# Attention with a mixture of experts on one core: the q and k projections of four batches moved ahead, and top-k operations issued one at a time

## Chip, core and metric

The kernel runs on one NeuronCore of one Trainium2 chip. The metric is the device time of one execution in microseconds. Engines are named as in the profile: PE (TensorE), DVE (VectorE), ACT (ScalarE), POOL (GpSimd), SP (the queue that issues most transfers).

## What is computed

The input is 16 rows (batches) of 512 tokens of 128 values. Two branches start from the same layer norm and are added to the input. Cut to what matters:

```python
xn = layernorm(x)                                   # (16, 512, 128)
q, k, v = split(xn @ Wqkv + bqkv)                   # 16 heads of 8
q, k = q*cos + rot(q)*sin, k*cos + rot(k)*sin       # cos and sin are the same table here
att  = softmax(q @ k.T / sqrt(8)) @ v @ Wout + bout
# experts: each of 16 experts takes its 32 best tokens of every batch
probs = softmax((silu(xn @ rw1) @ rw2).T)           # (16 batches, 16 experts, 512)
weights, idx = top_k(probs, 32); weights /= weights.sum()
y = (silu(xn[idx] @ w1) * (xn[idx] @ w2)) @ w3      # 256 hidden
out = x + att + scatter_add(y * weights, idx)
```

## The kernel before

Every engine runs one hand-written program over the same **steps**, from -12 to 255 (`LEAD` is 12, 16 steps to a batch). In a step PE makes four score tiles for the maxima, of the tiles 12 steps further on (L558, `score_for_max`), four score tiles for the exponentials (L575), and multiplies the four tiles of two steps ago by v (L587). DVE takes the maximum of each score tile (L919), ACT the exponential of each (L833). The score tiles of each kind rotate over three PSUM banks, so PE waits for DVE or ACT three tiles back. All engines are in order and meet only through semaphores; an engine can run ahead until it must wait.

The maxima of half a batch (a **chunk**) are transposed (task "c"), negated by ACT and DVE (L766, L924) and moved by SP into two extra rows of `q_stack` (L381, `move_cmax`). The exponentials of a chunk need them.

One **task** can be attached to each step. It runs on PE at the end of that step in the only remaining PSUM bank, `misc`, and what ACT, DVE, POOL and SP do with it follows in the next step. A table written by `schedule()` holds them: "l" (router logits of four batches), "q", "k", "v" of a batch, "c", "o" (output projection), "route" (the turned indices and weights of top-k), per expert "xe" (gathered tokens turned), "gate0", "value0", "gate1", "value1", "y0", "y1", and "n" at the end. Expert tasks are spread evenly over the steps from `FFN_FROM` to `FFN_TO` that have no other task.

What follows a q and k task:

- POOL first cuts x of the batch into two parts (`cut_x`, L1102 and L1104) in a single buffer, which the q task waits for and which is only rewritten once the k task before is done.
- ACT saves q and k (L713).
- POOL multiplies them by the table and cuts each into three bf16 parts (`split_qk`, L1131 to L1144), two instructions to a step over the five steps after k. There is one `split` buffer. From the second pair of instructions on, it waits until the batch before has been stored.
- SP stores the parts (`store_parts`, six transfers, L349) and, one step later before the change, loads the stacks of the batch (`fill_stacks`, L362).

```python
elif k == 1:
    pool.wait_ge(split_step, SPLIT_STEPS * b + at - 1)
    pool.wait_ge(split_out[n], 3 * DMA * b)
```

Top-k runs on DVE over 128 pairs of batch and expert at a time, in two halves t: four rounds of `max` (L946), `max_index` (L949) and `match_replace` (L951), the last round without the third. A round of three stands at the end of a step, behind its four maxima, in the steps -3, -1, 1, 3 and 7, 9, 11, 13 (`TOP_AT`), and four small operations (`weights`) follow in 5 and 14. Task "route" is in step 16; then POOL gathers the tokens of experts 0 and 1 (`gather`, L1155) and cuts w (`cut_w`); "xe" of expert 0 is in step 22, POOL cuts its result (`cut_e`, L1109 and L1111), and "gate0" of step 23 waits for that. After "y1" POOL weighs the result (L1166) and adds it to the output by four indirect transfers (L1172); "o" ends in an addition (L1185) and an accumulating transfer (L1188), which each wait until all additions before have landed. The last batch reads the output back (L474) and adds its own part.

SP also copies x to the output in 16 pieces (L449), in the steps below 24 with step % 3 < 2, and loads the weights of experts 0 and 1 (L418, L419) in the steps 6 and 7.

Of the kernel before, what the change touches and what calls it, by code (L numbers as in the profile page):

```python
# [16 lines left out]
P = 128  # L17
HEADS = 16
HD = 8
CAP = 32  # L20
# [18 lines left out]
LAST = 16 * NB  # L39
ROUTE = 16  # L40
FFN_FROM = 22
FFN_TO = LAST - 8


def schedule():

    at = {-11: ("l", 0), -7: ("l", 1), -6: ("q", 2), -5: ("k", 2), -4: ("c", 0), -3: ("l", 2), -2: ("v", 1),
          1: ("l", 3), ROUTE: ("route", 0)}
    for b in range(1, NB):
        if b > 2:  # L50
            at[16 * (b - 2) + 1] = ("q", b)
            at[16 * (b - 2) + 2] = ("k", b)
        if b > 1:
            at[16 * (b - 1) + 3] = ("v", b)
        at[16 * b + 11] = ("o", b - 1)
    for g in range(3):
        at[LAST - 10 + 4 * g] = ("n", g)
    for chunk in range(1, 2 * NB):
        at[8 * chunk - 4] = ("c", chunk)
    experts = [("xe", 0)]  # L60
# [7 lines left out]
    assert len(at) == 4 * NB - 6 + 2 * NB + 8 + len(experts)  # L68
    return at
# [42 lines left out]
def attention_and_experts(nc, x, Wqkv, bqkv, Wout, bout, rw1, rw2, w1, w2, w3, table, fill, out):  # L112
# [9 lines left out]
    xn_rows = nc.dram_tensor("xn_rows", (B * S, D), F32).ap()  # L122
    stack_dram = nc.dram_tensor("stack_dram", (2, 2, 6, P, S), BF16).ap()
    o_dram = nc.dram_tensor("o_dram", (2, HEADS, HD + 1, S), F32).ap()
    rden_dram = nc.dram_tensor("rden_dram", (2, HEADS, S), F32).ap()

    with ExitStack() as ctx:
# [177 lines left out]
        def _(sp):  # L305
# [34 lines left out]
            def store_parts(b):  # L340

                if b >= 2:
                    sp.wait_ge(stacks_in[(b - 2) % SLOTS], 4 * DMA * ((b - 2) // SLOTS + 1))
                for n in range(2):
                    sp.wait_ge(split_step, SPLIT_STEPS * b + (5 * n + 5 if b == 0 else SPLIT_STEPS - 1 + n))
                    at = 0
                    for part, c in enumerate((3, 2, 1)):
                        src = split[:, n, 0:c] if n == 0 else split[:, n, part:part + 1].broadcast_to([P, c, S])
                        sp.dma_start(stack_dram[b % 2, n, at:at + c].rearrange("c q s -> q c s"), src  # L349
                                     ).then_inc(split_out[n], DMA)  # L350
                        at += c

            def fill_stacks(b):
# [4 lines left out]
                for first, end in ((0, HEADS_FIRST), (HEADS_FIRST, 8)) if b == 0 else ((0, 8),):  # L358
                    for n, stack in enumerate((q_stack, k_stack)):
                        sp.wait_ge(split_out[n], 3 * DMA * (b + 1))  # L360
                        for r in range(2):
                            sp.dma_start(  # L362
                                stack[HALF * r:HALF * r + SCORE_ROWS, slot, first:end],
                                stack_dram[b % 2, n].rearrange("c (d r a) s -> r (c d) a s", r=2, a=8)[r][:, first:end]
                            ).then_inc(stacks_in[slot] if end == 8 else head_in, DMA)
# [66 lines left out]
            for step in range(-LEAD, LAST):  # L432
# [14 lines left out]
                if 0 <= step < 24 and step % 3 < 2:  # L447
                    piece = rows[(2 * step + 2) // 3 * S:(2 * step + 5) // 3 * S]
                    sp.dma_start(out_rows[(2 * step + 2) // 3 * S:(2 * step + 5) // 3 * S], piece).then_inc(out_in, DMA)  # L449
                if step == FFN_FROM - 16 or step == FFN_FROM - 15:  # L450
                    load_weights(step - FFN_FROM + 16)
                if step < 0:
                    continue
                if at == 2 and b > 0:
                    store_oT(b - 1, (b - 1) % 2, 3)
                    load_den(b - 1, (b - 1) % 2)
                elif at == 6:
                    if b < B - 1:
# [250 lines left out]
        def _(act):  # L709
# [114 lines left out]
            for step in range(-LEAD, LAST):  # L824
                for j in range(4):
                    m = 4 * step + j
                    if m == 0:
                        after_all(act, xn_out, DMA * B // 4)
                    if step >= 0:
# [5 lines left out]
                    if j == 0:  # L835
                        for b in hidden_rows(step - 1):
                            router_tanh(b)
                    if j == 0:
# [7 lines left out]
                    if j == 2:  # L846
                        for t in range(2):
                            if step == TOP_AT[t][0] + 1:
                                router_exp(t)
                            elif step == TOP_AT[t][3] + 1:  # L850
                                router_top(t)
# [6 lines left out]
        def _(dve):  # L858
# [80 lines left out]

            def next_eight(t, r):  # L940

                if r == 0:
                    dve.wait_ge(lg_in[t], 8 * DMA)
                source = router if r == 0 else left
                top = vals[:, t, 8 * r:8 * r + 8]
                chain(nc.vector.max(top, source[:, t, :]))  # L946
                if r == 0:
                    chain(nc.vector.tensor_scalar(rmax[:, t:t + 1], vals[:, t, 0:1], -1.0, None, ALU.mult))
                chain(nc.vector.max_index(idx[:, t, 8 * r:8 * r + 8], top, source[:, t, :]))  # L949
                if r < CAP // 8 - 1:  # L950
                    chain(nc.vector.match_replace(left[:, t, :], top, source[:, t, :], -3.0e38))  # L951
# [78 lines left out]
            for step in range(-LEAD, LAST):  # L1030
                for j in range(4):
# [4 lines left out]
                    if j == 3 and step % 16 == 4 and step >= 16:  # L1036
                        invert_den(step // 16 - 1)
                    if j == 1:
                        for b in hidden_rows(step - 1):
                            hidden(b)  # L1040
                for t in range(2):
                    if step in TOP_AT[t][0:4]:
                        next_eight(t, TOP_AT[t].index(step))
                    elif step == TOP_AT[t][4]:
                        weights(t)
# [16 lines left out]
        def _(pool):  # L1062
# [171 lines left out]
ROUTE_AT = (0, TOP_STEPS + 4)  # L1234
TOP_AT = ((-3, -1, 1, 3, 5), (7, 9, 11, 13, 14))

# [28 lines left out]
```

## Time and profile before

| | |
|---|---|
| median of 3 runs | 874.88 us (871.86 to 878.07) |
| the profiled execution | 876.38 us, span 874.6 us |
| PE busy | 789.6 us, 90% of the span |
| DVE busy | 744.4 us, 85% |
| ACT busy | 690.4 us, 79% |
| POOL busy | 491.9 us, 56% |
| mean granted PE clock | 0.976 of full |

The span is the time between the first and the last instruction; the execution's own time is 1.8 us longer. Busy shares are means over stages with different limits, so the stages are read one by one in the rows below.

### The profile page before, as it was taken

How to read it: one execution, taken by the hardware profiler on the slowest of the kernel's cores; microseconds unless marked ns; L12 is line 12 of the kernel's file. 1: busy time of each engine (PE TensorE's matmuls, PEld its weight loads, DVE VectorE, ACT ScalarE, POOL GpSimd, SP SyncE). 2: the span in 40 equal slices, each digit the busy share in tenths (PEclk: the TensorE clock that was granted, in tenths of full speed). 3: DMA queues.
4: the chain of work that ended last, by engine and by line, in shares of the span. 5: the costliest groups of instructions: out<-in, count | busy, mean ns of one | idle time of the engine just before them, and what ended most of it. 6: DMA issues, size and time to landing. Idle time of an engine off the chain costs nothing.

```text
span 874.6 us, 15064 instructions
## 1 busy us (share of the span) xinstructions
PE 789.6 (90%) x5146; PEld 255.3 (29%) x5146; DVE 744.4 (85%) x1312; ACT 690.4 (79%) x1367; POOL 491.9 (56%) x490
## 2 busy tenths in 40 slices
PE   4697768799999999999999999999999999999987
PEld 2232112233232323232333232323232323233222
DVE  6697989698989898989898999898989898989921
ACT  2893757588888888888888888888888878888885
POOL 7832002826686657566757584766676667462431
PEclk9898889899999999999999999999999999999999
DMA  9981632542847455462829273454637284741222
GB/s 247 267 199 42 160 118 67 173 73 53 172 77 166 68 149 86 125 106 64 176 36 200 37 181 59 121 112 120 117 77 165 54 172 76 166 67 31 33 41 37
DMA packets 93582, 98.20 MB, mean 112 GB/s; under 512 B 16005, under 2 KB 82566, under 8 KB 90358
## 3 DMA queue, kind: packets, MB, share of 16 engines
q1 hardware_dynamic: 74322, 84.91, 39.2%
q0 software_dynamic: 19184, 12.33, 11.4%
q8 instruction: 41, 0.67, 0.3%
q14 instruction: 35, 0.29, 0.1%
HBM read 53.49 MB, written 46.86 MB: 115 GB/s over the span
## 4 chain that ended last, share of the span: by engine, by line
PE 69%; DVE 17%; ACT 7%; issue 3%; DMA 2%; SPq 1%; ACTq 0%
PE psum L587 23%; PE psum L558 18%; DVE mx L919 12%; PE psum L575 7%; PE psum L521 7%; PE psum L682 4%; ACT probsT L833 4%; PE psum L539 2%; DVE xT L1006 2%; PE psum L616 2%; PE psum L500 2%; ACT xT L816 1%; DMA q_stack<-cmax 1%; ACT oT L786 1%; DVE xt L1010 1%
## 5 line engine op out<-in xcount | busy, mean ns | idle before, releaser
L919 DVE TENSOR_REDUCE mx<-psum 128x1 f32<-128x512 f32 x1024 | 645.9, 681 | 73.5 <-PE psum L558 65.7
L833 ACT ACTIVATE probsT<-psum 128x512 f32<-128x512 f32 x1024 | 570.2, 601 | 147.4 <-PE psum L575 143.1
L558 PE MATMUL psum<-k_stack,q_stack 48*128 48x512 bf16 x1024 | 329.0, 389 | 30.3 <-DVE mx L919 23.8
L575 PE MATMUL psum<-q_stack,k_stack 50*128 50x512 bf16 x1024 | 323.3, 388 | 9.7 <-DVE late L867 3.7
L587 PE MATMUL psum<-probsT,v_ones 128*32 128x512 f32 x2048 | 276.6, 612 | 10.9 <-ACT oT L786 7.3
L558 PEld LDWEIGHTS psum<-k_stack,q_stack 48*128 48x128 bf16 x1024 | 70.0, 94 | 355.0 <-DVE mx L919 322.7
L1155 POOL DMA_INDIRECT lg<-xn_rows,idx_all x64 | 63.4, 991 | 92.1 <-DVE w_all L970 75.2
L1172 POOL DMA_INDIRECT out_dram<-xt,idx_all x64 | 101.1, 1580 | 19.3 <-issue 14.6
L575 PEld LDWEIGHTS psum<-q_stack,k_stack 50*128 50x128 bf16 x1024 | 67.0, 94 | 24.5 <-ACT probsT L833 14.8
L587 PEld LDWEIGHTS psum<-probsT,v_ones 128*32 128x32 f32 x2048 | 41.9, 108 | 97.9 <-issue 53.1
L521 PE MATMUL psum<-e_split,w_split 128*128 128x512 f32 x192 | 62.4, 433 | 7.6 <-issue 5.6
L1131 POOL TENSOR_TENSOR full<-raw,consts 128x512 f32<-128x512 f32 x30 | 40.0, 1394 | 45.4 <-ACT raw L713 45.4
L1185 POOL TENSOR_TENSOR late<-late,bout_bv 128x512 f32<-128x512 f32 x15 | 19.1, 1271 | 55.6 <-ACT late L791 35.1
L1166 POOL TENSOR_TENSOR xt<-xt,w_all 128x512 f32<-128x512 f32 x16 | 16.6, 1040 | 46.0 <-ACT xt L821 38.4
L521 PEld LDWEIGHTS psum<-e_split,w_split 128*128 128x128 f32 x192 | 31.4, 190 | 37.5 <-issue 18.9
L1180 POOL TENSOR_TENSOR late<-late 128x512 f32<-128x512 f32 x15 | 21.4, 1427 | 36.0 <-DMA late<-rden_dram 36.0
L786 ACT COPY oT<-psum 128x512 f32<-128x512 f32 x64 | 38.0, 593 | 1.2 <-PE psum L587 1.2
L682 PE MATMUL psum<-w_sb,xt 128*128 128x128 f32 x256 | 37.1, 288 | 0.0
L1144 POOL TENSOR_TENSOR split<-rest,split 128x512 bf16<-128x512 f32 x30 | 36.3, 1305 | 0.0
L1138 POOL TENSOR_TENSOR rest<-full,split 128x512 f32<-128x512 f32 x30 | 35.2, 1233 | 0.0
L682 PEld LDWEIGHTS psum<-w_sb,xt 128*128 128x128 f32 x256 | 31.0, 191 | 12.6 <-issue 11.1
L1006 DVE SCALAR_TENSOR_TENSOR xT<-xT,psum 128x512 f32<-128x512 f32 x32 | 22.0, 688 | 13.3 <-ACT xT L816 13.3
(122 smaller groups left out, 622.6 us busy)
## 6 DMA issues: line engine op xcount, KB each, us to landing
stack_dram<-split SPq DMA_DIRECT2D x32, 384.0 KB, 4.5
q_stack<-stack_dram SPq DMA_DIRECT2D x30, 384.0 KB, 6.7
k_stack<-stack_dram SPq DMA_DIRECT2D x30, 384.0 KB, 8.2
stack_dram<-split SPq DMA_DIRECT2D x32, 256.0 KB, 3.7
o_dram<-oT SPq DMA_DIRECT2D x240, 18.0 KB
stack_dram<-split SPq DMA_DIRECT2D x32, 128.0 KB, 4.2
out_dram<-in_L_attn_x_dram SPq DMA_DIRECT2D x16, 256.0 KB, 3.4
w<-in_L_ffn_w_dram SPq DMA_DIRECT2D x32, 128.0 KB
```

The costliest lines, as they stand in the source:

```text
L521: last = nc.tensor.matmul(misc, weights[w], values[:, x], start=(n == 0), stop=(n == 2))
L558: nc.tensor.matmul(psum[:, SM[n % 3], :], q_stack[rows, b % SLOTS, a, m * P:(m + 1) * P], k_stack[rows, b % SLOTS, a, :], start=True, stop ...
L575: nc.tensor.matmul(psum[:, ST[m % 3], :], k_stack[rows, b % SLOTS, a, i * P:(i + 1) * P], q_stack[rows, b % SLOTS, a, :], start=True, stop ...
L587: last = nc.tensor.matmul(psum[32 * j:32 * j + 32, PV, :], v_ones[:, b % 2, i, head(g, j)[2], :], probsT[:, 4 * (step % 3) + j, :], start= ...
L682: last = nc.tensor.matmul(misc[:, t * P:(t + 1) * P], hT[:, f, t * P:(t + 1) * P], w3_sb[:, b % 2, f, :], start=(f == 0), stop=(f == NF - 1))
L786: nc.scalar.copy(oT[:, g % 2], psum[:, PV, :]).then_inc(oT_made, 1)
L833: nc.scalar.activation(probsT[:, 4 * (step % 3) + j, :], psum[:, ST[m % 3], :], ACT.Exp, scale=SCALE).then_inc(exp_done, 1)
L919: nc.vector.tensor_reduce(mx[:, chunk % 2, at:at + 1], psum[:, SM[n % 3], :], AX_X, ALU.max).then_inc(max_done, 1)
L1006: nc.vector.scalar_tensor_tensor(gated, th, 1.0, misc, ALU.add, ALU.mult).then_inc(misc_free, 1)
L1131: op = nc.gpsimd.tensor_tensor(full[:, n], raw[:, n], emb, ALU.mult)
L1155: nc.gpsimd.indirect_dma_start(xg[:, b % 2, t, :], None, xn_rows, bass.IndirectOffsetOnAxis(ap=idx_all[:, b * T + t:b * T + t + 1], axis=0 ...
L1172: nc.gpsimd.indirect_dma_start(out_rows, bass.IndirectOffsetOnAxis(ap=idx_all[:, b * T + t:b * T + t + 1], axis=0), ys[:, t, :], None, com ...
```

## The change

- q and k of the batches 3, 4, 5 and 6 move from the steps 17/18, 33/34, 49/50 and 65/66 to 2/3, 6/7, 10/11 and 14/15. `cut_x` of 3 to 6 moves to the steps -2, 5, 9, 13. `store_parts` of 3 to 6 moves to SP's steps 9, 13, 17, 21; `fill_stacks` stays where it was. The stacks in DRAM have a place for every batch instead of two, and a wait for their reuse goes.
- "route" moves from 16 to 13, "xe" of expert 0 from 22 to 17. The other expert tasks are spread over the free steps from 19 instead of 22, and up to 249 instead of 247. So "gate0" of expert 0 is in step 21, and the last "y1" in step 248 instead of 245. `gather(1)` moves behind the first `cut_e`.
- The weights of experts 0 and 1 are loaded in the steps 3 and 4 instead of 6 and 7.
- Top-k operations stand singly behind maxima: of the first half three in the steps -4 to -2 and eight in the steps 1 to 4 (two in a step), eleven of the second in 6 to 11; `weights` in 5 and 12.
- From step 0 on, ACT's tanh and DVE's multiplication for the router come one exponential and one maximum earlier.
- POOL takes the `split_qk` work of the older batch first.

```diff
-ROUTE = 16
-FFN_FROM = 22
-FFN_TO = LAST - 8
+ROUTE = 13
+FIRST_XE = 17
+FFN_FROM = 19
+EARLY = {3: 2, 4: 6, 5: 10, 6: 14}
+FFN_TO = LAST - 6
+
+def q_step(b):
+    return EARLY.get(b, 16 * (b - 2) + 1)
...
-            at[16 * (b - 2) + 1] = ("q", b)
-            at[16 * (b - 2) + 2] = ("k", b)
+            first = q_step(b)
+            at[first], at[first + 1] = ("q", b), ("k", b)
...
-    stack_dram = nc.dram_tensor("stack_dram", (2, 2, 6, P, S), BF16).ap()
+    stack_dram = nc.dram_tensor("stack_dram", (B, 2, 6, P, S), BF16).ap()
...
-                if b >= 2:
-                    sp.wait_ge(stacks_in[(b - 2) % SLOTS], 4 * DMA * ((b - 2) // SLOTS + 1))
...
-                if step == FFN_FROM - 16 or step == FFN_FROM - 15:
-                    load_weights(step - FFN_FROM + 16)
+                if step == 3 or step == 4:
+                    load_weights(step - 3)
                 if step < 0:
                     continue
+                for row in range(3, B):
+                    if step == q_step(row) + 7:
+                        store_parts(row)
...
-                elif at == 8 and 2 < b + 2 < B:
-                    store_parts(b + 2)
...
-            def next_eight(t, r):
+            def top_k(t, n):
+                r, part = divmod(n, 3)
...
-                    if j == 1:
+                    if j == (1 if step < 0 else 0):
                         for b in hidden_rows(step - 1):
                             hidden(b)
+                    if (step, j) in TOP_AT:
+                        top_k(*TOP_AT[step, j])
...
-                for back in range(5):
+                for back in reversed(range(5)):
...
-                if at == 11 and 0 <= b < B - 3:
-                    cut_x(b + 3)
+                for row in range(3, B):
+                    if step == (-2 if row == 3 else q_step(row - 1) + 3 if row in EARLY else 16 * (row - 3) + 11):
+                        cut_x(row)
                 if name == "route":
                     gather(0)
                     cut_w(0)
-                    gather(1)
                 elif name == "xe":
                     cut_e(no)
-                    if 0 < no < E - 1:
+                    if no < E - 1:
                         gather(no + 1)
...
-TOP_AT = ((-3, -1, 1, 3, 5), (7, 9, 11, 13, 14))
+TOP_AT = {(n - 4, 2): (0, n) for n in range(3)}
+TOP_AT.update({(1 + n // 2, 1 + 2 * (n % 2)): (0, n + 3) for n in range(TOP_STEPS - 4)})
+TOP_AT.update({(6 + n // 2, 1 + 2 * (n % 2)): (1, n) for n in range(TOP_STEPS - 1)})
+EXP_AT = (-3, 7)
+WEIGHTS_AT = (5, 12)
```

## Rows read from the trace of the kernel before

**Rows 1.** Four stretches by engine: steps -4 to 0, 1 to 12, 13 to 23, 32 to 223.
```profile
core 0: us, PE busy (x) PEld busy (x) DVE busy (x) ACT busy (x) POOL busy (x), PEclk, DMA share, GB/s
61.75:86.11 24.36, 18.46 (x69) 7.37 (x71) 19.98 (x37) 10.79 (x22) 9.78 (x11) 0.85 0.23 65
86.11:131.72 45.61, 34.17 (x196) 6.48 (x192) 41.41 (x79) 28.86 (x58) 0.00 (x0) 0.84 0.50 134
131.72:172.63 40.91, 31.51 (x204) 8.82 (x202) 31.71 (x63) 27.61 (x55) 23.02 (x25) 0.92 0.36 112
197.53:774.48 576.95, 551.55 (x3786) 178.03 (x3784) 520.79 (x857) 485.83 (x955) 377.18 (x350) 1.00 0.53 112
```

**Rows 2.** The exponentials alone over 16 steps with 3 taskless steps, then with 2.
```profile
629.76:677.46 47.70, 35.54 (x65) 1.00 0.52 115
677.46:725.82 48.36, 35.78 (x66) 1.00 0.53 110
```

**Rows 3.** PE groups by line: the q and k tasks (three matmuls each).
```profile
L521 PE MATMUL psum<-x_split,wqk_split 128*128 128x512 f32 x84 | 27.5, 435 | 1.1 <-DVE w_all L970 0.6 <-DVE xT L1006 0.5
```

**Rows 4.** DVE in order of time: start, us, what; idle before it in brackets.
```profile
78.26 0.69 DVE L946 MAX8 vals<-left 128x8 f32<-128x512 f32 x1
79.85 0.68 DVE L951 MATCH_REPLACE8 left<-vals,left 128x512 f32<-128x512 f32 x1
80.56 1.29 DVE L919 TENSOR_REDUCE mx<-psum 128x1 f32<-128x512 f32 x2
...
86.11 1.29 DVE L919 TENSOR_REDUCE mx<-psum 128x1 f32<-128x512 f32 x2 [1.85 <-PE psum L558]
...
139.22 0.23 DVE L956 TENSOR_SCALAR xT<-idx,consts 128x32 f32<-128x32 uint32 x1
```

**Rows 5.** SP's queue and PE around the second chunk's maxima, in order of time.
```profile
94.35 4.00 SPq L349 DMA_DIRECT2D stack_dram<-split  x6
...
101.89 1.19 SPq L381 DMA_DIRECT2D q_stack<-cmax  x2
...
103.79 1.04 SPq L418 DMA_DIRECT2D w<-in_L_ffn_w_dram  x2
...
111.96 0.39 PE L575 MATMUL psum<-q_stack,k_stack 50*128 50x512 bf16 x2 [3.54 <-DMA q_stack<-cmax]
```

**Rows 6.** The third chunk's maxima on DVE, SP behind them, and SP at batch 3.
```profile
132.37 0.28 DVE L924 SCALAR_TENSOR_TENSOR cmax<-psum,cmax 32x128 bf16<-32x128 f32 x1
133.89 0.60 SPq L449 DMA_DIRECT2D out_dram<-in_L_attn_x_dram  x1
...
167.40 4.05 SPq L349 DMA_DIRECT2D stack_dram<-split  x6
...
173.91 0.77 SPq L362 DMA_DIRECT2D k_stack<-stack_dram  x2
```

**Rows 7.** Transfers of the stacks, from issue to landing.
```profile
DMA to landing us min/median/max: 2.1/4.8/10.4
```

**Rows 8.** POOL in order of time, steps 17 to 23.
```profile
147.37 1.25 POOL L1155 DMA_INDIRECT lg<-xn_rows,idx_all  x1 [75.16 <-DVE w_all L970]
...
152.41 0.62 POOL L1117 CAST w_split<-w 128x512 fp32r<-128x512 f32 x1
...
161.72 1.16 POOL L1135 CAST split<-full 128x512 bf16<-128x512 f32 x2
162.85 2.26 POOL L1138 TENSOR_TENSOR rest<-full,split 128x512 f32<-128x512 f32 x2
...
169.07 1.26 POOL L1111 TENSOR_TENSOR e_split<-late,e_split 128x512 fp32r<-128x512 f32 x1
```

**Rows 9.** PE and DVE at the first "gate0".
```profile
170.44 1.62 PE L521 MATMUL psum<-e_split,w_split 128*128 128x512 f32 x3 [5.62 <-issue]
...
172.63 0.69 DVE L919 TENSOR_REDUCE mx<-psum 128x1 f32<-128x512 f32 x1 [6.71 <-PE psum L558]
```

**Rows 10.** The end: POOL and SP in order of time.
```profile
847.81 1.54 POOL L1172 DMA_INDIRECT out_dram<-xt,idx_all  x1 [0.30 <-issue]
...
856.79 1.26 POOL L1185 TENSOR_TENSOR late<-late,bout_bv 128x512 f32<-128x512 f32 x1 [6.14 <-ACT late L791]
...
862.92 0.41 SPq L474 DMA_DIRECT2D late<-out_dram  x1
```

More of the change, by code:

```diff
@@ L39 @@
 LAST = 16 * NB
-ROUTE = 16
-FFN_FROM = 22
-FFN_TO = LAST - 8
+ROUTE = 13
[5 more added lines that the diff above has]
+    return EARLY.get(b, 16 * (b - 2) + 1)
 def schedule():
     at = {-11: ("l", 0), -7: ("l", 1), -6: ("q", 2), -5: ("k", 2), -4: ("c", 0), -3: ("l", 2), -2: ("v", 1),
-          1: ("l", 3), ROUTE: ("route", 0)}
+          1: ("l", 3), ROUTE: ("route", 0), FIRST_XE: ("xe", 0)}
     for b in range(1, NB):
         if b > 2:
-            at[16 * (b - 2) + 1] = ("q", b)
-            at[16 * (b - 2) + 2] = ("k", b)
+            first = q_step(b)
+            at[first], at[first + 1] = ("q", b), ("k", b)
         if b > 1:
@@ L59, in schedule @@
         at[8 * chunk - 4] = ("c", chunk)
-    experts = [("xe", 0)]
+    experts = []
     for e in range(16):
@@ L67, in schedule @@
         at[free[n * len(free) // len(experts)]] = task
-    assert len(at) == 4 * NB - 6 + 2 * NB + 8 + len(experts)
+    assert len(at) == 4 * NB - 6 + 2 * NB + 9 + len(experts)
     return at
@@ L348, in store_parts @@
                         src = split[:, n, 0:c] if n == 0 else split[:, n, part:part + 1].broadcast_to([P, c, S])
-                        sp.dma_start(stack_dram[b % 2, n, at:at + c].rearrange("c q s -> q c s"), src
+                        sp.dma_start(stack_dram[b, n, at:at + c].rearrange("c q s -> q c s"), src
                                      ).then_inc(split_out[n], DMA)
@@ L363, in fill_stacks @@
                                 stack[HALF * r:HALF * r + SCORE_ROWS, slot, first:end],
-                                stack_dram[b % 2, n].rearrange("c (d r a) s -> r (c d) a s", r=2, a=8)[r][:, first:end]
+                                stack_dram[b, n].rearrange("c (d r a) s -> r (c d) a s", r=2, a=8)[r][:, first:end]
                             ).then_inc(stacks_in[slot] if end == 8 else head_in, DMA)
@@ L828, in _ @@
                         after_all(act, xn_out, DMA * B // 4)
+                    if j == 0:
+                        for b in hidden_rows(step - 1):
+                            router_tanh(b)
                     if step >= 0:
@@ L834, in _ @@
                                              scale=SCALE).then_inc(exp_done, 1)
-                    if j == 0:
-                        for b in hidden_rows(step - 1):
-                            router_tanh(b)
                     if j == 0:
@@ L847, in _ @@
                         for t in range(2):
-                            if step == TOP_AT[t][0] + 1:
+                            if step == EXP_AT[t]:
                                 router_exp(t)
-                            elif step == TOP_AT[t][3] + 1:
+                            elif step == WEIGHTS_AT[t]:
                                 router_top(t)
@@ L938, in chain @@
                 dve.wait_ge(route_step, steps[0])
-            def next_eight(t, r):
-                if r == 0:
-                    dve.wait_ge(lg_in[t], 8 * DMA)
+            def top_k(t, n):
+                r, part = divmod(n, 3)
                 source = router if r == 0 else left
                 top = vals[:, t, 8 * r:8 * r + 8]
[L946 to L950, printed above, removed]
+                if part == 0:
+                    if r == 0:
+                        dve.wait_ge(lg_in[t], 8 * DMA)
+                    chain(nc.vector.max(top, source[:, t, :]))
+                    if r == 0:
+                        chain(nc.vector.tensor_scalar(rmax[:, t:t + 1], vals[:, t, 0:1], -1.0, None, ALU.mult))
+                elif part == 1:
+                    chain(nc.vector.max_index(idx[:, t, 8 * r:8 * r + 8], top, source[:, t, :]))
+                else:
                     chain(nc.vector.match_replace(left[:, t, :], top, source[:, t, :], -3.0e38))
@@ L1037, in _ @@
                         invert_den(step // 16 - 1)
-                    if j == 1:
+                    if j == (1 if step < 0 else 0):
                         for b in hidden_rows(step - 1):
                             hidden(b)
+                    if (step, j) in TOP_AT:
+                        top_k(*TOP_AT[step, j])
                 for t in range(2):
-                    if step in TOP_AT[t][0:4]:
-                        next_eight(t, TOP_AT[t].index(step))
-                    elif step == TOP_AT[t][4]:
+                    if step == WEIGHTS_AT[t]:
                         weights(t)
```

## The prediction

> **What bounds the kernel now.** I read it by stage, since the shares of the page mix them: first a table of stretches, then within the early ones DVE, SP and POOL in order of time. In steps 32 to 223 a batch of 16 steps takes 48.1 us (576.95 over 12 batches), PE is busy 96% of it, DVE 90%, ACT 84%, POOL 65%: PE sets the pace, by its eight score tiles, the products with v and the task [rows 1]. In steps 1 to 12 it is another kernel: 45.61 us for 12 steps, 3.80 a step instead of 3.00, DVE busy 41.41 of it, PE 34.17, POOL nothing at all [rows 1]. Top-k's DVE work is what is added there. The reader is to see that PE has 11 us and POOL everything to spare in that stretch, while the later batches have no PE time left. Steps 13 to 23 take 40.91 us, of which 6.71 are one stall of DVE behind PE: PE stood 5.62 us in front of the first "gate0", though "xe" had been done, since `cut_e` comes on POOL behind two gathers, `cut_w` and the whole split of batch 3 [rows 1, 8, 9]. In steps -4 to 0, 24.36 us, DVE is busy 19.98 [rows 1].
>
> I follow three points, each the start of DVE's first maximum of a step: step 1 at 86.1, step 13 at 131.7, step 24 at 172.6 [rows 1, 9].
>
> **Part 1, steps -4 to 0.** A round of three top-k operations takes 2.3 us from start to the next maximum (80.56 - 78.26) and its third starts 1.6 in, so a max with its index is 1.5 [rows 4]. Before, this stretch had one full round with the first minimum of one small operation (2.5) and a second round (2.3). After, it has three single operations, 2.5. So 2.3 us of work leave. DVE's idle time here is 24.36 - 19.98 = 4.4, much of it behind the end of a round: PE, with three banks, has stopped meanwhile and has to start again, 1.85 us before step 1 alone [rows 1, 4]. I take half of it as recovered, less 0.3, as the first operation now sits in step -4 and may wait for its logits: 1.9. Together 4.2, step 1 at **81.9**. Bounds: only the moved work (83.8), or all idle time gone (79.4).
>
> **Part 2, steps 1 to 12.** DVE's work goes from 41.4 busy by one more round of the first half (2.3), the max and index of the second half's last round (1.5) and its `weights`, four small operations like the 0.23 one, 0.9: 46.1 us [rows 1, 4]. The 4.2 us of DVE idle time of before (45.61 - 41.41) came behind bunched rounds and in one other place, below. With single operations PE is never blocked for more than 0.8 us beyond its three tiles, so I count the idle time as gone, outside that place. The six moved tasks that fall here (q and k of 3, 4 and 5) cost PE 27.5 / 28 = 0.98 us each [rows 3], 5.9 in all, covered by 46.1 - 34.2 = 11.9 of PE slack [rows 1]. If PE ran at half clock, as parts of this stretch do (mean 0.84, [rows 1]), that cover would be thin; it is the loss side.
>
> The other place: the exponentials of step 8 need the second chunk's maxima. SP issued them at 101.89, right when ready, and PE stood 3.54 us for their landing, at 111.96, since stores and loads of batch 2 and pieces of x, issued from 94.35 on, were ahead of them in the same transfers [rows 5]. After, the two weight loads (three transfers each, two of them 1.04 us of issue) stand in front of this transfer on SP and 768 KB more in front of it in the engines. Stream start to landing was 17.6 us (111.96 - 94.35); ahead were the stores and loads of batch 2 (1.57 MB each, by the code's shapes) and two pieces of x (0.5 MB), so some 210 GB/s, and the weights' 0.77 MB are 3 to 3.7 us; I take 3, so 20.6. The stream starts after the last logits, 4 us earlier than before with step 1: 90.4 + 20.6 = 111.0. PE would come there at 108.6 or so: a stall of **2.4**, bounds 0 and 5. The Trainium skill, "DMA: Bandwidth & Descriptors", section on queues, rings and completion order, says that on each DMA engine descriptors are consumed in ring order; by that the load moved ahead delays what is queued behind it, and the 10 us from issue to landing here agree. Step 13: 81.9 + 46.1 + 2.4 = **130.4**, so 1.3 ahead of before.
>
> **Part 3, steps 13 to 23: a new wait.** POOL's split of batch 5 can't write its parts before batch 4's are stored, and the store of batch 4 is in SP's step 13. Ahead of it in that step SP waits for the third chunk's maxima, which DVE finishes in its own step 13: 132.65, 0.93 after the step's start. Then come their transfers and a piece of x, until 134.49, 2.8 after the step's start [rows 6]. Six store issues take 4.05; the load that waits for them started 173.91 - 171.45 = 2.5 later, with two other issues between, so I take 2.2 for the last landing [rows 6]: 9.1 us after the step's start. Queued on POOL behind that wait are a cast (0.6), then `cut_x` of batch 6 (1.9, as `cut_e`, whose second instruction ends at 170.33 [rows 8]): 11.6. The q task of batch 6, at the end of step 14, waits for `cut_x`. DVE's work in steps 13 and 14 is eight maxima, 4.8, the low part 0.2 and saving the route 1.45, so it would be through at 6.5; PE would have reached the task at about 5. After the like wait at "gate0", DVE's next maximum came 2.3 after POOL's end (172.63 - 170.33) [rows 8, 9]. So step 15 starts at 13.9 instead of 6.5: **a new stall of 7.4 us**, bounds 5 and 11 (the longest landing of a stack transfer was 10.4 instead of the median 4.8, [rows 7]).
>
> Behind `cut_x`, POOL has: subtraction 2.3, `gather(0)` 5.0 (147.37 to 152.41), `cut_w` 2.0, casts 1.2, subtraction 2.3, the first pair of batch 6 2.5: 26.9 [rows 8]. Its next cast waits for the store of batch 5, issued 23.2 to 27.3, landed 29.5. Cast 0.6, subtraction 2.3, `cut_e` 1.9: **34.3**. PE needs it at the end of step 21. From step 15 at 13.9, with one step at lower clock (3.9, like the step that followed the old stall) and six of 2.9 to 3.0, step 22 starts at 35, so PE is there at about 34: the old stall of 6.71 is gone, nearly to the tenth, and any delay on POOL brings it back. Steps 22 and 23 with a task each take 3.2: step 24 at 41.4. Hence step 24 at 130.4 + 41.4 = **171.8**, 0.8 ahead of before. The stage takes 41.4 after against 40.9: one stall has been exchanged for another.
>
> **Part 4, the rest.** From step 24 to 244 there are 179 tasks instead of 188: six q and k tasks less, and three expert tasks that are done earlier or later. What one task costs is bounded by its PE time, 0.98 [rows 3], and from below by batches with one taskless step more: the eight with two take 48.15, the four with three 47.94, 0.21 apart (one of each kind stands in [rows 2]). I take 0.5, nearer to the middle as PE is busy 96% and not all: **-4.5**, bounds -1.9 and -8.8. In the last steps, one task more: +0.4.
>
> The end: the last "y1" comes three steps later, some 8 us. Its last scatter ended at 849.35 and the addition of "o" stood until 856.79 for ACT, so there are 7.4 us of cover [rows 10]. The scatters also have to land before that addition, so 2 of them or so come through to the read of the output at 862.92, which itself has about a microsecond in hand. **+0.7**, bounds 0 and 4.
>
> Costed at nothing: the larger DRAM tensor and the dropped wait (its batch's loads had long been done); the order of POOL's split; the earlier tanh (ACT has slack in that stretch); saving q and k on ACT, which is busy 28.9 of 45.6 us there [rows 1].
>
> **Sum.** -0.8 - 4.5 + 0.4 + 0.7 = -4.2. The profiled execution took 876.38, so 872.2; it lay 1.5 above the median of the runs, so against the median 874.9 the forecast is **871**, 0.5% faster. About 1% is what a measurement of this kernel can tell from no change.
>
> **Rivals.**
>
> *The early work is all hidden* (faster). If POOL's split of batch 5 doesn't hold the q task, since the store lands or is issued earlier than I read it, the 7.4 us stall goes, and "gate0" has slack besides. For it: 0% POOL and 75% PE in the stretch that receives the work [rows 1]. Against it: the order in SP's step 13. 871 - 7.4 gives 863; with a task worth 0.7 instead of 0.5, 861. I take 862. The Trainium skill, "Perfetto Trace Analysis", section on the optimization strategy, says that regimes with different most-contended engines may gain by being interleaved; by that rule alone the result would be this one. The trace bears out its premise, but not the absence of the wait.
>
> *The landings of the stores run in series with POOL* (slower). Two stores (batches 4 and 5) lie in POOL's chain up to `cut_e`. With landings of 5.6 us more (10.4 against 4.8, [rows 7]), as they may be beside gathers and pieces of x, `cut_e` ends 11 us later, and the whole of it passes to PE: 882. It is slower than before from 2.1 us more a landing. For it: the transfers of batch 2 took that long in the same region [rows 5]. Against: in steps 13 to 23 the transfer engines are busy 0.36 of the time [rows 1].
>
> *Steady tasks are worth little* (no change). If the pace of the later batches is set by the round of DVE, ACT and PE together, a task costs the 0.21 of the lower bound: 871 + 2.6, and with the early idle time half recovered 875.
>
> **Chances.** Forecast 0.50 (866 to 876), all hidden 0.25 (862), landings in series 0.13 (882), worth little 0.12 (875). The range reaches from the first rival with its 0.98 a task, 859, to the second at 882. Faster by over 1% (below 866.1) takes the first rival and a little of the forecast, 0.28; slower by over 1% (above 883.6) the far end of the second, 0.05.
>
> **What would show it.** Between steps -4 and 12, DVE without idle time but for one gap before step 8 of about 2 us. A PE gap of some 6 us before the three matmuls of batch 6's q, with POOL's cast waiting for a stack store and SP's store behind the chunk's transfer. No gap, or a small one, before the first "gate0" at about 165. From step 32 on, 48 us a batch still, but fewer tasks. The forecast is wrong if PE runs at half clock through steps 1 to 12, or if POOL's wait ends before PE comes.

## The result: 0.4% slower, and the profile after

The changed kernel takes 877.79 us (median of 20 runs, 875.99 to 883.47) against 874.94 us of the kernel before (20 runs on the same chips); the ratio is 1.0036, 95% interval 1.0023 to 1.0050. The forecast was 871. The profiled execution took 877.7 us (span 875.9), so 1.4 more than the profiled one of before, which lay 1.4 above its own median.

First the four stretches again, cut at the same steps: -4 to 0, 1 to 12, 13 to 23, 32 to 223. Columns as in [rows 1].

```profile
core 0: us, PE busy (x) PEld busy (x) DVE busy (x) ACT busy (x) POOL busy (x), PEclk, DMA share, GB/s
61.17:80.06 18.89, 16.65 (x69) 6.18 (x71) 17.58 (x32) 11.35 (x23) 9.80 (x11) 0.95 0.30 90
80.06:127.43 47.37, 37.88 (x224) 9.76 (x220) 46.40 (x91) 33.75 (x68) 24.76 (x26) 0.95 0.57 162
127.43:172.30 44.87, 32.74 (x204) 9.93 (x208) 30.70 (x58) 27.11 (x53) 29.65 (x32) 0.89 0.44 138
197.97:772.19 574.22, 544.54 (x3752) 173.10 (x3750) 520.64 (x857) 481.20 (x946) 341.78 (x311) 1.00 0.50 104
```

Against [rows 1]: 5.5 us less before step 1, with DVE busy 93% instead of 82%; 1.8 more in steps 1 to 12, where DVE now has hardly a pause (46.40 of 47.37); 4.0 more in steps 13 to 23, with less done by DVE; and 2.7 less in 192 steps, in which PE has 7.0 us less to do. The 45.61 us of steps 1 to 12 in [rows 1] are long for that kernel: two kernels of the experiments below whose programs are the same up to step 12 (the one-line change of a gather, and twelve experts) took 43.4 and 43.1. Against these the changed kernel needs some 4 us more there, not 1.8.

Most of the loss in the third stretch is one gap. PE, DVE, POOL and SP at batch 6's q task, in order of time; the bracket is idle time before the instruction, and what ended it:

```profile
140.43 1.62 PE L527 MATMUL psum<-x_split,wqk_split 128*128 128x512 f32 x3 [8.94 <-POOL x_split L1113]
```
```profile
142.62 0.69 DVE L925 TENSOR_REDUCE mx<-psum 128x1 f32<-128x512 f32 x1 [8.66 <-PE psum L564]
```
```profile
119.53 2.28 POOL L1153 TENSOR_TENSOR split<-rest,split 128x512 bf16<-128x512 f32 x2
...
135.77 0.61 POOL L1144 CAST split<-full 128x512 bf16<-128x512 f32 x1 [10.01 <-DMA stack_dram<-split]
137.81 0.62 POOL L1144 CAST split<-full 128x512 bf16<-128x512 f32 x1 [1.43 <-DMA stack_dram<-split]
138.37 0.62 POOL L1111 CAST x_split<-xT 128x512 fp32r<-128x512 f32 x1
139.06 1.26 POOL L1113 TENSOR_TENSOR x_split<-xT,x_split 128x512 fp32r<-128x512 f32 x1
...
161.63 1.27 POOL L1120 TENSOR_TENSOR e_split<-late,e_split 128x512 fp32r<-128x512 f32 x1
```
```profile
128.33 1.19 SPq L386 DMA_DIRECT2D q_stack<-cmax  x2
129.57 0.60 SPq L454 DMA_DIRECT2D out_dram<-in_L_attn_x_dram  x1
130.21 4.90 SPq L354 DMA_DIRECT2D stack_dram<-split  x6
...
152.03 3.88 SPq L354 DMA_DIRECT2D stack_dram<-split  x6
...
160.05 0.59 SPq L403 DMA_DIRECT2D den<-o_dram  x1
...
170.13 3.89 SPq L354 DMA_DIRECT2D stack_dram<-split  x6
...
176.40 0.35 SPq L411 DMA_DIRECT2D rden_dram<-rden  x1
178.37 0.70 SPq L416 DMA_DIRECT2D late<-rden_dram  x1
```

Read it backwards: PE's three matmuls follow `cut_x` (139.06 + 1.26), that follows the second cast, that the landing of batch 4's store, and the store was issued at 130.21 although POOL had finished those parts at 121.8 (119.53 + 2.28), because SP stood before the third chunk's maxima, which came at 128.33. The old 5.62 us wait of PE in front of the first "gate0" [rows 9] is gone; `cut_e` ended at 162.90 (161.63 + 1.27) and PE came to "gate0" at 164.43.

The last five SP rows show what the forecast didn't have. SP reaches batch 5's store in step 17 and stands there until POOL is nearly through (152.03), with the first batch's denominators queued behind (160.05). It stands again at batch 6's store (170.13), with the reciprocals behind (176.40, 178.37). Two DVE gaps come of it, at steps 20 and 27. At the first DVE itself waits for the denominators. To the second the way is longer: POOL waits for the spread reciprocals, and PE's output projection (task "o") for POOL:

```profile
162.96 0.55 DVE L936 RECIPROCAL rden<-den 128x64 f32<-128x64 f32 x1 [1.52 <-DMA den<-o_dram]
...
183.80 1.26 POOL L1189 TENSOR_TENSOR late<-late 128x512 f32<-128x512 f32 x1 [12.59 <-DMA late<-rden_dram]
...
185.12 1.16 PE L622 MATMUL psum<-wo,late 128*128 128x128 f32 x8 [2.25 <-POOL late L1189]
...
186.63 1.29 DVE L925 TENSOR_REDUCE mx<-psum 128x1 f32<-128x512 f32 x2 [2.66 <-PE psum L564]
```

The end, POOL and SP: the last scatters end at 856.3, the addition waits for their landing, and the output is read at 865.77 instead of 862.92 [rows 10].

```profile
854.78 1.54 POOL L1181 DMA_INDIRECT out_dram<-xt,idx_all  x1 [0.30 <-issue]
...
858.23 1.27 POOL L1194 TENSOR_TENSOR late<-late,bout_bv 128x512 f32<-128x512 f32 x1 [1.90 <-DMA out_dram<-xt,idx_all]
```
```profile
865.77 0.40 SPq L480 DMA_DIRECT2D late<-out_dram  x1
```

### The profile page after: what moved, and what is told of

Read it like the earlier page. It is cut to its first block, busy times and chain, and to the rows that moved or that the text cites. A ratio compares the mean times of both kernels' runs of the same rounds, so it can differ in the third digit from the quotient of the medians.

```text
span 875.9 us, 15064 instructions
## 1 busy us (share of the span) xinstructions
PE 785.8 (90%) x5146; PEld 254.4 (29%) x5146; DVE 744.9 (85%) x1312; ACT 690.8 (79%) x1367; POOL 492.6 (56%) x490
## 4 chain that ended last, share of the span: by engine, by line
PE 64%; DVE 17%; ACT 7%; DMA 4%; issue 3%; POOL 3%; SPq 2%; ACTq 0%; POOLq 0%
PE psum L593 21%; PE psum L564 16%; DVE mx L925 11%; PE psum L527 7%; PE psum L581 7%; PE psum L688 4%; ACT probsT L842 3%; DVE xT L1015 2%; PE psum L622 2%; PE psum L545 2%; PE psum L506 2%; ACT xT L822 1%; SPq L354 1%; POOL lg L1164 1%; PE psum L495 1%
## 5 line engine op out<-in xcount | busy, mean ns | idle before, releaser
L564 PE MATMUL psum<-k_stack,q_stack 48*128 48x512 bf16 x1024 | 328.9, 386 | 37.3 <-DVE mx L925 30.9
L593 PE MATMUL psum<-probsT,v_ones 128*32 128x512 f32 x2048 | 274.5, 607 | 11.3 <-ACT oT L792 7.1
L581 PEld LDWEIGHTS psum<-q_stack,k_stack 50*128 50x128 bf16 x1024 | 67.0, 94 | 17.8 <-ACT probsT L842 14.8
L1189 POOL TENSOR_TENSOR late<-late 128x512 f32<-128x512 f32 x15 | 23.8, 1584 | 52.8 <-DMA late<-rden_dram 52.7
L1118 POOL CAST e_split<-late 128x512 fp32r<-128x512 f32 x16 | 9.8, 609 | 50.2 <-ACT late L813 50.2
L527 PE MATMUL psum<-x_split,wqk_split 128*128 128x512 f32 x84 | 28.4, 447 | 8.9 <-POOL x_split L1113 8.9
L1126 POOL CAST w_split<-w 128x512 fp32r<-128x512 f32 x16 | 9.8, 610 | 45.0 <-PE psum L527 44.8
```

The source lines that it names most:

```text
L527: last = nc.tensor.matmul(misc, weights[w], values[:, x], start=(n == 0), stop=(n == 2))
L564: nc.tensor.matmul(psum[:, SM[n % 3], :], q_stack[rows, b % SLOTS, a, m * P:(m + 1) * P], k_stack[rows, b % SLOTS, a, :], start=True, stop ...
L581: nc.tensor.matmul(psum[:, ST[m % 3], :], k_stack[rows, b % SLOTS, a, i * P:(i + 1) * P], q_stack[rows, b % SLOTS, a, :], start=True, stop ...
L593: last = nc.tensor.matmul(psum[32 * j:32 * j + 32, PV, :], v_ones[:, b % 2, i, head(g, j)[2], :], probsT[:, 4 * (step % 3) + j, :], start= ...
```

## Experiments

Ratios are to the kernel before, on the same chip. Theory A was: what top-k's new order gains is spent by the early q and k work, through POOL's and SP's queues. Theory B: the loss is in the top-k or route part.

**All four batches back in their old steps.**

```diff
-EARLY = {3: 2, 4: 6, 5: 10, 6: 14}
-FIRST_XE = 17
+EARLY = {}
+FIRST_XE = 16
```

> The changed kernel with q and k of batches 3 to 6 back in their old steps (17/18, 33/34, 49/50, 65/66) and their stores with them; top-k singly, route in step 13 and the early loads kept; xe of expert 0 in step 16, since 17 is taken. Theory A (the early q and k work costs more by its chain of stores than its PE time gives back): the 8.66 us gap before batch 6's q task goes, step 24 starts 8 to 10 us earlier, at 162 to 164, the six tasks that come back cost about 0.2 us each, and the time is 8 to 10 us under the changed kernel, about 868, ratio to before 0.990 to 0.993. Theory B (the early work pays and the loss is in the top-k or route part): at or above the changed kernel, 878 to 881.

863.51 us, ratio 0.9870 (0.9839 to 0.9901): 14 us under the changed kernel, more than theory A said, and, with the run of top-k alone below, the fastest kernel of the study that leaves nothing out. Theory A counted the one long gap; the two SP gaps (1.52 and 2.66) go with it. Its stretches, same steps but the last, which is 32 to 95:

```profile
core 0: us, PE busy (x) PEld busy (x) DVE busy (x) ACT busy (x) POOL busy (x), PEclk, DMA share, GB/s
...
80.11:125.38 45.27, 31.61 (x200) 6.85 (x200) 44.43 (x87) 29.93 (x59) 0.00 (x0) 0.96 0.50 135
125.38:160.04 34.66, 30.80 (x208) 9.13 (x200) 31.16 (x61) 27.74 (x56) 20.91 (x22) 1.00 0.30 86
183.64:375.21 191.57, 182.97 (x1256) 58.67 (x1254) 173.56 (x286) 162.17 (x318) 126.53 (x117) 1.00 0.55 113
```

(These are cut at ACT's first exponential of the step, within 0.9 us of DVE's first maximum.) Cut at DVE's maxima like the changed kernel, steps 1 to 12 take 46.3 us instead of 47.4, steps 13 to 23 take 34.1 instead of 44.9, and steps 24 to 31 take 23.3 instead of 25.6. The 1.1 us of steps 1 to 12 are what the early q and k work costs where it lands. And steps 32 to 95 take 191.6 with q and k of 4, 5 and 6 in them, where the changed kernel took 190.9 without. Some expert tasks have moved out in exchange, so these are three tasks more in all, for 0.7 us; over steps 32 to 239 they are six more, for nothing (623.1 against 623.0). Theory B falls.

**Batch 4's store one SP step earlier.**

```diff
-                    if step == q_step(row) + 7:
+                    if step == q_step(row) + (6 if row == 4 else 7):
```

> The changed kernel with one edit: the store of batch 4's parts one SP step earlier, 12, so ahead of the wait for the third chunk's maxima. Theory A (the q task of batch 6 waits for this store, which is held by its place on SP): batch 4's store starts at about 122 instead of 130, the 8.66 us gap of DVE goes to under 2 us, and the time falls by 5 to 8 us, to 870 to 873, ratio to before 0.994 to 0.998; what is lost again comes at the first gate0, if POOL is not done. Rival (POOL's total work in the stretch is the limit, or landings beside other transfers): the gap moves to the first gate0 and the time falls by under 2 us.

869.96 us, ratio 0.9940 (0.9918 to 0.9963): 7.8 us from one place in a queue. The store is issued before the chunk's transfers, `cut_x` of batch 6 follows the casts at once, and the 8.66 us gap of DVE is none above 0.35 us in steps 13 to 15:

```profile
118.69 3.87 SPq L354 DMA_DIRECT2D stack_dram<-split  x6
129.54 1.18 SPq L386 DMA_DIRECT2D q_stack<-cmax  x2
```
```profile
125.50 1.16 POOL L1144 CAST split<-full 128x512 bf16<-128x512 f32 x2
126.61 0.61 POOL L1111 CAST x_split<-xT 128x512 fp32r<-128x512 f32 x1
```
```profile
135.49 1.29 DVE L925 TENSOR_REDUCE mx<-psum 128x1 f32<-128x512 f32 x2 [0.33 <-PE psum L564]
```

The denominators are still late (1.73 us of DVE idle), and PE's clock falls behind that (mean 0.79 in steps 20 to 23). Theory A holds for this term.

**Only batches 3 and 4 early.** `EARLY = {3: 2, 4: 6}`, `FIRST_XE = 16`.

> The changed kernel with only batches 3 and 4 moved early, 5 and 6 back in their old steps (xe of expert 0 in step 16, as in the run with all of them back). Theory A (the loss is the chain of stores, which starts with the split of batch 5 waiting for the store of batch 4, and a q or k task is worth nothing in the steady steps): no gap at step 14 or at the first gate0, and the time equals that with all four back, 862 to 866. Rival 1 (a moved task is worth 0.5 us): 2 us less than that. Rival 2 (early q and k cost as such, by PE, SP or transfers beside top-k): 867 to 871, halfway to the changed kernel.

865.1 us, ratio 0.9892 (0.9857 to 0.9927), within theory A's range, and its interval overlaps that of the kernel with all four late: without a split that waits for a store and is itself waited for, early tasks cost about as much as they gain. By the profiles, steps 1 to 23 are 2.5 us longer than with all four late (82.8 against 80.3) and steps 32 to 239 are 1.0 shorter (622.0 against 623.1), so a small part of rival 2 is there too.

**Batch 6's store behind the reciprocals.** The same line, `+ (9 if row == 6 else 7)`.

> The changed kernel with the store of batch 6 in SP's step 23 instead of 21, so behind the first batch's reciprocal sums. Theory A (the 2.66 us gap of DVE at step 27 comes because SP stands before that store, with the sums' transfers queued behind it): the gap at step 27 goes and the time falls by 1.5 to 2.5 us, to about 876. Rival (POOL or PE is late anyway): no change, 877.8.

875.69 us, ratio 1.0008 (0.9982 to 1.0033), 2.1 below the changed kernel, whose interval (1.0023 to 1.0050) overlaps this one: the medians alone don't show a gain. The profile does show the mechanism, and steps 24 to 31 take 23.3 us instead of 25.6. SP issues the reciprocals before the store now, and at step 27 DVE's longest pause is 0.34:

```profile
168.49 0.69 SPq L416 DMA_DIRECT2D late<-rden_dram  x1
169.22 4.46 SPq L354 DMA_DIRECT2D stack_dram<-split  x6
```
```profile
181.60 1.29 DVE L925 TENSOR_REDUCE mx<-psum 128x1 f32<-128x512 f32 x2 [0.34 <-PE psum L564]
```

**The end two steps earlier.** `FFN_TO = LAST - 8` in the changed kernel.

> The changed kernel with the last expert task's limit back from 250 to 248 (expert tasks spread over the steps 19 to 247), nothing else. Theory A (the end lost 2.2 us since the last scatters land later and hold the last batch's read of the output): the read is issued at 863 to 864 instead of 865.8 and the time falls by 1 to 2 us, to 876 to 877. Rival (the end is set by the last groups of exponentials): no change, 877.8.

876.33 us, ratio 1.0017 (0.9996 to 1.0038), 1.5 less, again with overlapping intervals. In the profile the output is read at 862.18 instead of 865.77, and DVE waits 1.92 us for it instead of 5.17. With all q and k back as well:

> The kernel with q and k of batches 3 to 6 back in their old steps (863.5 as measured), and the last expert task's limit back from 250 to 248. Theory A (the later end costs 1.5 us whatever comes before it): 862. Rival: the same 863.5.

865.48 us, ratio 0.9890 (0.9873 to 0.9906): no gain here, so theory A fails for this base. The last 15 steps are 0.8 us shorter, as in the other pair (41.35 against 42.18), but steps 32 to 95 take 193.5 instead of 191.6, with as many tasks in them. That the expert tasks fall on other steps is what differs there; why this costs time is not shown.

**Three mends, q and k still early.** Store of 4 in step 12, of 6 in step 23, `FFN_TO = LAST - 8`.

> The changed kernel with three mends at once and q and k still early: the store of batch 4 in SP's step 12, that of batch 6 in step 23, the last expert task's limit 248. Theory A (the three losses are separate: 7.8, 0 to 2, 1.5 us): 867 to 869, still 4 to 6 us above the kernel with q and k late, because the store of batch 5 still holds SP ahead of the first batch's sums at step 20. Rival (early q and k pay once the waits are mended): 863 or less.

866.56 us, ratio 0.9916 (0.9897 to 0.9935). The losses add up about as said (877.8 less 7.8, 2.1 and 1.5 is 866.4), and early q and k don't beat late ones (0.9870 and 0.9890).

**Top-k singly, route in step 16 as before, q and k late.** `ROUTE = 16`, `FIRST_XE = 22`, `FFN_FROM = 23`, `FFN_TO = LAST - 8`, `EARLY = {}`.

> q and k late, route back in step 16, xe of expert 0 in 22, gate0 in 23, expert tasks up to 247 as before; what stays of the change is top-k singly (and the earlier tanh and weight loads). Step 13 should start 5 to 6 us earlier than before the change. The gather and the split of batch 3 then stand before the first cut_e again. Theory A (route's place is worth the old stall): DVE stalls 5 to 7 us at the first gate0, and the time is 868 to 871. Rival (the stall is shorter, since top-k ends earlier while route waits for its step): 863 to 866.

863.67 us, ratio 0.9870 (0.9838 to 0.9901). The rival is right: route's earlier step is worth nothing. But the cause isn't that top-k ends earlier; this kernel also has the gather of expert 1 behind the first `cut_e`. That alone, in the kernel before:

```diff
                     cut_w(0)
-                    gather(1)
                 elif name == "xe":
                     cut_e(no)
-                    if 0 < no < E - 1:
+                    if no < E - 1:
                         gather(no + 1)
```

> The kernel before the change with one edit: the gather of expert 1 behind the first cut_e instead of ahead of it. Theory A (the 6.71 us stall of DVE at the first gate0 was made by the two gathers ahead of cut_e on POOL; one gather is 5.0 us of POOL): the stall goes to 1 to 2 us, and the time falls by 4 to 6 us, to 869 to 871, ratio 0.993 to 0.995. Then of the 12 us that singly issued top-k with the rest of the reordering gave, some 5 belong to this one line. Rival (the split of batch 3 or the early start of gate0 right behind xe makes the stall): under 2 us.

869.98 us, ratio 0.9943 (0.9929 to 0.9957). The 6.71 us stall of DVE [rows 9] is 1.69:

```profile
168.85 0.69 DVE L919 TENSOR_REDUCE mx<-psum 128x1 f32<-128x512 f32 x1 [1.69 <-PE psum L558]
```

So of the 11 us that the rest of the change is worth, 5 are this line, and 6 or so are left for top-k's single operations with the smaller moves beside them (by subtraction; they were not run apart).

**What a task costs in the steady steps.** First fewer tasks: twelve experts instead of sixteen, in the kernel before (the output lacks four experts).

> The kernel before the change with experts 12 to 15 left out (their tasks, gathers, loads and scatters; the output lacks their part), the remaining expert tasks spread over the same steps: 28 tasks fewer, almost all in the steady steps. If a task is worth 0.5 us there (my prediction), the time falls by 14 us, to 861; if it is worth its PE time of 0.98, by 27, to 848; if it is worth 0.2, as the 9 tasks fewer of the changed kernel suggest, by 6, to 869.

864.6 us, ratio 0.9883 (0.9851 to 0.9915). The profile gives 8.9 us less in steps 32 to 239 for 25 tasks fewer: 0.36 each, with their DVE, ACT and POOL work gone as well. Then less work in each task: one product of three in q, k, gate and value, in the kernel before (the two that correct the rounding of the split are left out).

```diff
-                for n, (w, x) in enumerate(((0, 0), (0, 1), (1, 0))):
+                for n, (w, x) in enumerate(((0, 0),)):
```

> The kernel before with one of the three products in each q, k, gate and value task (the two that correct the rounding of the split are left out), so two matmuls of 512 columns fewer in 92 tasks, about 0.6 us of PE time each, 55 us in all; ACT's, DVE's and POOL's work stays. If PE's work sets the pace of the steady steps (my prediction's reason for a gain), the time falls by 25 us or more, to under 850. If the steady steps are set by something else, as the unchanged 623.0 us for steps 32 to 239 with six q and k tasks more suggests, it falls by under 10 us, to 865 or above.

858.02 us, ratio 0.9809 (0.9775 to 0.9843): between the two. And in the kernel with q and k late, the same two products left out of the q and k tasks of batches 3 to 15 only; all three made twice in them; and one more reduction on DVE behind each of them.

> The kernel with q and k of batches 3 to 6 back in their old steps (863.5), with one product instead of three in each q and k task from batch 3 on (the two that correct the rounding are left out): 52 matmuls of 512 columns fewer, 11 us at the 0.21 us a matmul that the doubling cost. If PE alone sets the pace: 10 to 11 us less, 853. If PE stands at a balance with DVE or ACT, so that work added to it costs in full and work taken away gives little: 1 to 5 us less, 859 to 862.

> The kernel with q and k of batches 3 to 6 back in their old steps (863.5), with the three products of each q and k task from batch 3 on made twice (26 tasks, same result): 78 matmuls of 512 columns more, some 17 to 25 us of PE time in steady steps. If a q or k task stands in slack (as the equal 623.0 us of steps 32 to 239 with six more of them suggests), the time rises by under 3 us. If PE time is worth 0.4 of itself everywhere (as the run with one product suggests: 16.7 us for 43.3 us of PE), it rises by 7 to 10, to 871 to 873.

> The kernel with q and k of batches 3 to 6 back in their old steps (863.5), with one more reduction over 512 columns on DVE (0.68 us, of a constant table, its result unused) in the step behind each q and k task from batch 3 on, 26 in all, 17.7 us of DVE time. If PE alone sets the pace in these steps, DVE (90% busy) hides them: under 3 us more. If DVE stands at the balance with PE: 6 to 16 us more, 870 to 879.

858.76 (0.9822, 0.9798 to 0.9847), 879.64 (1.0065, 1.0048 to 1.0081) and 867.0 (0.9912, 0.9894 to 0.9930; see the last section on this one). Steps 32 to 239 of four of these kernels: one product, three, six, three with more DVE work; behind each stretch its length, then PE and so on.

```profile
186.03:803.48 617.45, 584.77 (x4039) 185.26 (x4037) 562.68 (x928) 523.33 (x1032) 391.02 (x361) 1.00 0.51 108
```
```profile
183.64:806.70 623.06, 594.67 (x4087) 191.18 (x4085) 564.28 (x928) 524.61 (x1032) 391.24 (x361) 1.00 0.51 107
```
```profile
184.68:822.52 637.84, 610.50 (x4159) 204.09 (x4157) 564.84 (x928) 524.45 (x1032) 391.26 (x361) 1.00 0.50 104
```
```profile
188.00:811.47 623.47, 595.07 (x4087) 191.35 (x4085) 575.59 (x952) 524.64 (x1032) 391.11 (x361) 1.00 0.52 107
```

PE work added costs 14.8 us for 15.8 of busy time, nearly all of it. PE work taken away gives 5.6 for 9.9, a bit over half. 11.3 us of DVE work added cost 0.4. So PE does set the pace, but it stands just at the edge where something else would; that it isn't DVE alone, the last row shows. What takes over when PE has less to do, no run shows. The other kernels, by steps 32 to 239:

| kernel | PE busy | length |
|---|---|---|
| one product everywhere | 566.3 | 609.1 |
| twelve experts | 576.6 | 615.8 |
| changed kernel | 590.3 | 623.0 |
| three mends | 591.2 | 624.0 |
| q and k late | 594.7 | 623.1 |
| q and k late, end at 248 | 596.5 | 626.0 |
| before | 597.1 | 624.7 |

Where work was left out, a microsecond of PE's busy time was worth 0.4 to 0.6 (15.7 us for 30.9 and 8.9 for 20.5, both against before; 5.6 for 9.9). The table's rows don't lie on one line: the layout of the expert tasks has its own share. The kernel with q and k late and the one that ends at 248 besides are 2.9 us apart with 175 and 176 tasks, and the changed kernel has 4.4 us less PE work than the former and the same length.

## Why the prediction was wrong

The forecast had the sign wrong. Its 871 was 7 us off at the median: outside the 866 to 876 to which it gave 0.50, inside the outer range of 859 to 882. The step that failed is the worth of a task in the steady steps, 0.5 us, where this pair of profiles shows 0.2 and the others between nothing and 0.4 (part 4); beside it, SP's own waits were put at nothing and the end was sized too small. The new wait of part 3 came out in its place and near its size.

**Part 1, steps -4 to 0.** Step 1 was to start at 81.9; it did at 80.06. Nearly all idle time went, close to the bound of 79.4, where I had taken half.

**Part 2, steps 1 to 12.** DVE's work was to be 46.1; it is 46.4. The moved q and k tasks were hidden but for 1.1 us (47.4 against 46.3 with q and k late). The 2.4 us stall at the second chunk's maxima did not come: the larger queue of transfers in front cleared in time, as the transfers began at 86.5 instead of the 90.4 that I had, and moved 214 GB/s up to 100 us and 299 in the ten after that, where I had counted with 210. Step 13 at 127.43 against 130.4, with 3.0 us more gain than forecast.

**Part 3, the new wait.** Right in place and cause, shown by the run with the store one step earlier. Forecast: `cut_x` ended 11.6 us after step 13's start and DVE stalled 7.4; measured 12.9 (140.32 - 127.43) and 8.66. `cut_e` was to be through 34.3 after it and was at 35.5 (162.90), before PE came to "gate0" at 164.4. What was missing: SP itself stands at a store that isn't ready, and the transfers of the first batch's denominators are queued behind. I had named for POOL's and PE's waits who stands behind them, and not for SP's in steps 17 and 21. That is the DVE gap of 1.52 at step 20 and the one of 2.66 at step 27; the latter's mend was worth 2.3 us in steps 24 to 31 and 2.1 by medians that are not clear of noise. Step 24 started at 172.3 against 171.8 forecast, which is luck: errors of -3.0 up to step 13 and +3.5 behind it cancelled.

**Part 4, a task's worth, the step that failed.** "I take 0.5, nearer to the middle as PE is busy 96%". In steps 32 to 239 the profiles differ by 1.7 us for eight tasks, 0.21 each. That this is the lower bound to the digit is luck, as that bound was the difference of two means over batches that differ by over 1 us among themselves. Two other pairs give 0.34 to 0.36 (the two kernels that end at 248: 626.0 against 624.0 for six tasks; twelve experts: 8.9 for 25), and q and k late against the changed kernel gives nothing for six. So of -4.5 came -1.7. Two mistakes are in it. The 0.98 us upper bound was a modelled busy time that overlaps with its neighbours; doubling showed 0.2 us a matmul, 0.6 a task. And a busy share of 96% says which engine would be slower with more work, not what less work gives: added products cost nearly all of their time, those taken away gave a bit over half.

**The end.** +0.7 and +0.4 forecast; by the profiles it is 0.84 in the last steps (240 to 254) and 1.8 behind them. The scatters' landing had less cover than I gave it; bounds 0 and 4 held it.

By the profiles then, with the forecast in brackets: -0.3 to step 24 (-0.8), +0.8 from there to step 32 with the SP gap (0), -1.7 for the tasks (-4.5), +0.8 and +1.8 at the end (+0.4 and +0.7), together +1.4 (-4.2). Of the 2.85 us between the medians the other 1.5 is the profiled execution of before, which lay that much above its median; its long steps 1 to 12 are the likely place, which isn't shown.

**The rivals.** "All hidden" asked for the wait to be gone; with it mended and q and k early, 866.6, not 862. "Steady tasks are worth little" is what happened, and I had given it 0.12 and 875, because I priced it without SP's gaps and with the small end. The slower rival, landings in series, didn't occur: batch 4's store landed 7.6 us after its first issue (137.81), near my 6.3, not 5.6 beyond it.

## What to carry to other kernels

A busy share of 96% doesn't price a task: add work to one group and take work from it, and see both slopes, before moving it for its time. Before moving an engine's work to where that engine idles, check every queue that it passes, and for each in-order queue, the transfer queue included, who stands behind an instruction that isn't ready. One transfer issued ahead of a wait instead of behind it was worth 7.8 us here, one gather behind a cut instead of ahead 5, and the whole relocation of eight tasks nothing, even with the waits mended (866.6 against 865.5 and 863.5).

## What the runs showed of the hardware

Kernels whose programs are the same up to step 0 start it up to 6 us apart: DVE's step -11 began at 36.5 us in one profile, 38.5 in another and 42.9 in a third, and from there to step 1 the last two took 41.5 us both. That is the start, when the inputs are loaded; what in it varies isn't shown. It may be much of the spread of 8 us between executions of one kernel, but only one of each was profiled. The run with more DVE work has 4.4 us of its profile's difference there and 0.4 in its steady steps, so its median says little on DVE. Steps 1 to 12 vary as well: 45.6 us in the profile of before and 43.4 and 43.1 with the same program up to there; 50.2 in the run with one store earlier, which differs in step 12 alone, and 47.4 in four others with the same early tasks. Later stretches repeat closely: steps 32 to 95 took 190.89, 190.90 and 190.90 us in three kernels with the same table of tasks.

PE's clock follows a stall: the three matmuls behind the 8.94 us wait took 1.62 us, at a granted clock of 0.50 (136.1 to 146.2 us), the lower of the two levels, 1.2 GHz; three like them took 0.97 at 106.17, where PE had been busy and the clock was 1.00 (100 to 110 us). After the old "gate0" wait of 5.62 us it was 1.62 as well, at 0.50 (168 to 174 us) [rows 9]. Behind the shorter gap at step 27 the eight matmuls at 186.75 took 1.06 us, as before it. A long wait isn't all that goes before a fall: the clock was 0.50 from 112.2 to 115.4 us too, with no wait of PE above 1.44 us in the 14 us ahead of it.
